# A graph-transformer layer: where VectorE takes up the gathered batches, and where GpSimd computes powers

### What does this kernel compute?

```python
xn = layernorm(x)                                    # x: 6250 x 256
# GNN branch: for the first 6250 edges, rows of xt are gathered by edge
xt = (xn @ weight).reshape(-1, 4, 64)
alpha = softmax(leaky_relu(alpha_l[row] + alpha_r[col], 0.01), axis=1)
gnn = tile(einsum('nh,nhd->nd', alpha[:n], xt[col[:n]]), 4)
# mix branch: linear attention, gated
q, k, v = split(xn @ Wqkv);  k = softmax(k, over all nodes)
context = einsum('bnhd,bnhv->bhdv', k, v)            # needs every node
gate = sigmoid(gelu(ln(xn) @ Wg1 + bg1) @ Wg2 + bg2)
mix = (q @ context) * gate @ Wproj + bproj
x = x + gnn + mix
# expert layer: 8 experts, 256 -> 1024 -> 256, the two best per node
probs = softmax(ln(x) @ Wr + br);  top_p, top_idx = top_k(probs, 2)
x = x + sum(weights * expert(top_idx, ln(x)))
```

### What was edited?

The dictionaries that place the batches' logits, exponentials, mixing and additions are set anew. `head_logits(5)` moves from ahead of the context chain to behind it, and `alphas(5)` into unit 0; `add_rows(4)` and `add_rows(5)` stand ahead of the chain where `add_rows(3)` stood. In the units, additions are placed by a dictionary of their own (`B_ADD`) instead of in each unit. `BEFORE_GATHER` has GpSimd compute powers for 1 and 3 units ahead of batches 8 and 9, instead of 2 and 4. `second(0)` moves from the end of unit 6 to right behind the gating of unit 7. SyncE's load of `b2` moves behind the first stores and loads of the expert stage.

```diff
--- before.py
+++ after.py
@@ -227,15 +227,16 @@
         rs_ready = {t: batch_of[t] + 1 for t in range(NT)}
 
         A1B_LOGITS, A1B_ALPHA, A1B_MIX = {24: 0, 38: 1}, {27: 0, 41: 1}, {30: 0}
-        A2_LOGITS, A2_ALPHA, A2_MIX = {3: 2, 7: 3, 12: 4}, {3: 2, 7: 3, 12: 4}, {1: 1, 5: 2, 9: 3}
+        A2_LOGITS, A2_ALPHA, A2_MIX = {4: 2, 9: 3, 12: 4}, {4: 2, 9: 3, 12: 4}, {2: 1, 5: 2, 10: 3}
         A2_ADD = {11: 1}
-        BEFORE_GATHER = {8: 2, 9: 4}
-        B_LOGITS, B_ALPHA, B_MIX = {0: 6, 3: 7, 4: 8, 7: 9}, {1: 6, 4: 7, 5: 8, 8: 9}, {0: 5, 1: 6, 4: 7, 5: 8, 8: 9}
-
-        SCALED = [0, 0, 0, 0, 1, 2, 3, 4, 5, 7, 9, 10, 11, 12, 13, 14]
-
-
-        FIRST, SECOND, COUNTED, PLACED, LISTED = {6: 0, 11: 1}, {6: 0, 12: 1}, {7: 0, 13: 1}, {7: 0, 14: 1}, {10: 0}
+        BEFORE_GATHER = {8: 1, 9: 3}
+        B_LOGITS, B_ALPHA, B_MIX = {0: 6, 2: 7, 4: 8, 5: 9}, {0: 5, 1: 6, 3: 7, 5: 8, 6: 9}, {0: 5, 1: 6, 3: 7, 5: 8, 6: 9}
+        B_ADD = {2: 6, 4: 7, 8: 9, 9: NB}
+
+        SCALED = [0, 0, 0, 0, 1, 3, 3, 4, 5, 7, 9, 10, 11, 12, 13, 14]
+
+
+        FIRST, SECOND, COUNTED, PLACED, LISTED = {6: 0, 11: 1}, {7: 0, 12: 1}, {7: 0, 13: 1}, {7: 0, 14: 1}, {10: 0}
 
         def stored(b, j):
             return 16 * len([v for v in range(NU) if UNITS[v][0] < b and v % 2 == j])
@@ -332,11 +333,6 @@
                     sp.wait_ge(s_list, 1)
                     fetch_w1(0, 0)
                     fetch_w1(1, 1)
-                if u == 13:
-                    for j in range(2):
-                        sp.wait_ge(b_outd[j], stored(36, j))
-                    sp.wait_ge(b_xf, 36)
-                    sp.dma_start(b2_all, b2).then_inc(l_b2, 16)
                 if u == NU + 1:
                     for t in range(2, 4):
                         store(t, t - 2, 1)
@@ -350,6 +346,10 @@
                     for t in range(2):
                         store(t, t, 0)
                         load(t, t, 0)
+                    for j in range(2):
+                        sp.wait_ge(b_outd[j], stored(36, j))
+                    sp.wait_ge(b_xf, 36)
+                    sp.dma_start(b2_all, b2).then_inc(l_b2, 16)
 
             def step_w(s, u, h):
                 fetch_w1(s + 2, u)
@@ -673,7 +673,6 @@
                 nc.scalar.activation(kall[:, a * C:b * C], kall[:, a * C:b * C], ACT.Exp).then_inc(k_exp, 1)
                 if i in A2_ALPHA:
                     alphas(A2_ALPHA[i])
-            alphas(5)
             act.wait_ge(p_dve, DV["half"])
             act.wait_ge(c_tr, 1)
             nc.scalar.copy(c2T[:, 0, :], bank[6][:, 0:C]).then_inc(c_c2T, 1)
@@ -964,9 +963,9 @@
                     head_mix(A2_MIX[i])
                 if i in A2_ADD:
                     add_rows(A2_ADD[i])
-            add_rows(3)
+            add_rows(4)
             head_mix(4)
-            head_logits(5)
+            add_rows(5)
 
 
             dve.wait_ge(k_ctx, NT)
@@ -988,6 +987,7 @@
                                                op0=ALU.mult, op1=ALU.mult).then_inc(c_bd, 1)
             dve.wait_ge(c_m1, 1)
             nc.vector.tensor_copy(m1[:, 1, :], bank[3][:, 0:C]).then_inc(c_m1c, 1)
+            head_logits(5)
 
             def gated(u):
                 a, b = UNITS[u]
@@ -1147,8 +1147,8 @@
             for u in range(NU + 2):
                 if u < NU:
                     gated(u)
-                if u == 0:
-                    add_rows((UNITS[0][1] - 1) // EB + 1)
+                if u in SECOND:
+                    second(SECOND[u])
                 if u == NU + 1:
                     turn(0, 0, 0)
                     turn(1, 1, 0)
@@ -1158,18 +1158,14 @@
                     for t in range(*UNITS[u - 1]):
                         new_rows(t)
                     scales2(u - 1)
-                    if u < 9:
-                        add_rows((UNITS[u][1] - 1) // EB + 1)
                 if u in B_MIX:
                     head_mix(B_MIX[u])
-                if u == 9:
-                    add_rows(NB)
+                if u in B_ADD:
+                    add_rows(B_ADD[u])
                 if u in B_LOGITS:
                     head_logits(B_LOGITS[u])
                 if u in FIRST:
                     first(FIRST[u])
-                if u in SECOND:
-                    second(SECOND[u])
                 if u in PLACED:
                     place(PLACED[u])
                 if u in LISTED:
```

### What did one profiled run look like?

The page is one execution under the profiler, slowest core; times in us unless marked ns, Lnnn a source line. Parts: engine busy times, 40 slices in busy tenths (PEclk is TensorE's granted clock), DMA queues, the critical chain, the costliest instruction groups (busy, mean ns, idle before and its releaser), DMA issues.

```text
span 1107.0 us, 25005 instructions
## 1 busy us (share of the span) xinstructions
PE 1051.3 (95%) x6224; PEld 913.6 (83%) x6225; DVE 368.5 (33%) x1158; ACT 494.9 (45%) x1423; POOL 577.0 (52%) x582
## 2 busy tenths in 40 slices
PE   8999988798985999999999999999999999999996
PEld 6667877454555899899999999999999999999995
DVE  5562575467862552112111111111111111111111
ACT  2656631244455565344444444444444444444441
POOL 2554778574755765776674444333344444444322
PEclk9999989799996999999999999999999999999998
DMA  9323223265486777877788877777777877777772
GB/s 286 117 79 105 51 56 94 71 191 178 142 283 212 202 224 201 241 224 209 217 251 231 227 227 221 222 224 226 226 227 227 226 223 224 223 224 223 223 210 34
DMA packets 150632, 213.17 MB, mean 193 GB/s; under 512 B 77120, under 2 KB 130368, under 8 KB 136000
## 3 DMA queue, kind: packets, MB, share of 16 engines
q1 hardware_dynamic: 121888, 176.26, 50.8%
q0 software_dynamic: 27456, 36.39, 15.1%
q10 hardware_dynamic: 1248, 0.08, 0.1%
HBM read 164.01 MB, written 48.66 MB: 192 GB/s over the span
## 4 chain that ended last, share of the span: by engine, by line
PE 73%; DMA 7%; POOL 6%; DVE 6%; issue 5%; ACT 1%; DVEq 1%; POOLq 1%; SPq 0%; ACTq 0%
PE bank L1448 29%; PE bank L1459 28%; PE bank L1239 10%; PE bank L1328 4%; POOL slots L492 2%; POOL RING L474 2%; DMA RING<-x4p,GM 1%; POOL RING L477 1%; DMA rows_out<-RING,GM 1%; PE bank L1234 1%; DMA X<-slots 1%; PE bank L1371 1%; POOL RING L522 1%; DMA rows_out<-X 1%; ACT KX L696 1%
## 5 line engine op out<-in xcount | busy, mean ns | idle before, releaser
L752 ACT ACTIVATE HGT<-bank,GM 128x128 f32<-128x128 f32 x840 | 228.1, 383 | 367.3 <-PE bank L1448 367.2
L1459 PE MATMUL bank<-KX,HGT 128*128 x1680 | 379.9, 379 | 0.2 <-ACT HGT L752 0.2
L1459 PEld LDWEIGHTS bank<-KX,HGT 128*128 128x128 f32 x1680 | 311.3, 190 | 38.4 <-issue 0.4
L534 POOL DMA_INDIRECT rows_out<-RING,GM x105 | 167.7, 1598 | 272.0 <-DMA rows_out<-RING,GM 127.5
L1448 PEld LDWEIGHTS bank<-RING,GM 128*128 128x128 f32 x1696 | 199.8, 194 | 16.4 <-issue 14.0
L1448 PE MATMUL bank<-RING,GM 128*128 128x128 f32 x1696 | 200.9, 277 | 12.3 <-issue 11.4
L1448 PEld LDWEIGHTS bank<-RING,X 128*128 128x128 f32 x1664 | 193.7, 192 | 6.9 <-issue 4.4
L1448 PE MATMUL bank<-RING,X 128*128 128x128 f32 x1664 | 194.4, 275 | 3.3 <-issue 3.3
L1182 DVE TENSOR_TENSOR RING<-bank,X 128x256 f32<-128x256 f32 x105 | 44.6, 425 | 355.2 <-PE bank L1459 291.4
L522 POOL DMA_INDIRECT RING<-x4p,GM x105 | 105.6, 1005 | 87.5 <-POOL GM L519 73.5
L721 ACT ACTIVATE RING<-RING,GM 128x128 f32<-128x128 f32 x210 | 108.5, 641 | 27.4 <-DVE RING L1145 27.4
(11 more groups left out here) (232 smaller groups left out, 848.9 us busy)
## 6 DMA issues: line engine op xcount, KB each, us to landing
GM<-w_in SPq DMA_DIRECT2D x53, 1024.0 KB
X<-w_in SPq DMA_DIRECT2D x52, 1024.0 KB
regroup<-RING SPq DMA_DIRECT2D x105, 128.0 KB
RING<-regroup SPq DMA_DIRECT2D x105, 128.0 KB
KX<-w_in SPq DMA_DIRECT2D x8, 1024.0 KB, 5.7
xt_table<-KX SPq DMA_DIRECT2D x7, 1036.0 KB, 4.6
X<-x_in SPq DMA_DIRECT2D x6, 896.0 KB, 10.9
rows_out<-X SPq DMA_DIRECT2D x7, 512.0 KB, 3.5
```

The source lines that it names most:

```text
L534: nc.gpsimd.indirect_dma_start(out=out, out_offset=bass.IndirectOffsetOnAxis(ap=idx[:, 2 + u:3 + u], axis=0), in_=yw[:, u, :], in_offset=N ...
L752: last = nc.scalar.activation(hidT[:, u, c * P:(c + 1) * P], bank[4 + 2 * u + c // HC][:, ds(c % HC * P, P)], ACT.Gelu, bias=b1_sb[:, ds(e ...
L1459: mm = nc.tensor.matmul(bank[1 + u][:, 0:C], hidT[:, u, c * P:(c + 1) * P], w2_all[:, ds(e * (2 * HC * C) + c * C, C)], start=(c == 0), st ...
```

### How long did it take before?

| what | value |
|---|---|
| time, median of 3 | 1106.29 us (1105.6 to 1108.14) |
| the profiled execution | 1108.8 us, span 1107.0 us, mean granted clock 0.973 |
| busy over the span: TensorE / VectorE / ScalarE / GpSimd | 95% / 33% / 45% / 52% |
| chain that ended last, by engine | TensorE 73%, DMA 7%, GpSimd 6%, VectorE 6%, issue 5% |
| of it, the expert stage's two matmul lines (L1448, L1459) | 29% and 28% |
| TensorE busy from 175 to 200 us, granted clock | 16.58 of 25 us, 0.86 |
| TensorE busy from 250 to 275 us, granted clock | 20.34 of 25 us, 0.93 |
| TensorE busy from 325 to 350 us, granted clock | 9.71 of 25 us, 0.66 |

### Did it help?

About level: a run takes 0.38% less time than it did.

The changed kernel takes 1102.34 us, median of 7 (1099.73 to 1105.24), against 1106.29 us before (1105.6 to 1108.14): ratio 0.9962, 95% interval 0.9946 to 0.9977. It is faster by 4 us, where 13 were forecast, and outside the range of 1086 to 1100 us. The profiled executions were 1108.8 us before and 1102.09 us after; the one of before lies 2.5 us over its median, so their difference of 6.7 us overstates the gain.

The account below looks back on a forecast made before the run. The prediction took waits through VectorE to bound the stretch changed, and TensorE the expert stage. It summed 8 + 1 + 5 = 14 us saved, less 1 us for gather waits, to 1093 us, range 1086 to 1100.

Parts of the forecast that it names:

- The chain's start: Context chain ahead of the first mixing product: starts at about 189 to 190 instead of 197 us, saving 7 to 8.
- a faster first product: First mixing product after the context chain, 5.95 us against 3.70 later: 1 to 2 us of its slowness saved.
- The later gathers aren't the new limit: GpSimd's eighth gather, waiting 7.89 us for batch 5's mixing, moves forward by as much, so later gathers don't limit.
- a small wait: Batch 6's logits, taken up in the first unit, will wait a little; no separate size given.
- One microsecond had been set aside for new waits: New waits on gathers: 1 us taken off the summed saving of 14 us.
- Unit 7: forecast 5 us saved: Around unit 7, TensorE's idle for VectorE's routing and a slow mixing product: about 5 us saved.
- batch 9's mixing beside the first choice: Unit 6 gets this added work, so only about 5 of some 10 us around unit 7 count as saved.
- some 10: Loss around unit 7 in us: TensorE idles of 4.25 and 1.01, and a mixing product of 5.34 instead of 3.70.
- The expert stage shifts with the units: Expert stage, bound by TensorE, starts when routing's scatters and first gathers are done; both shift with the units.
- The strongest way to be slower: VectorE waits for batches 6, 8, 9 inside units, TensorE starves at lower clock; near 1112 us; chance of slower 0.03.

### Why was the prediction wrong?

**The main cause.** The context chain did start earlier, but most of that lead was lost in the units. VectorE takes its work in the order of its program, and the change has it take up the last GNN batch's logits in unit 5, when the gather is still under way. It stood 4.67 us there, then mixed that batch (3.2 us) ahead of the first expert choice, and so gated unit 7 late; TensorE idled 2.74 and then 5.91 us. With that batch alone put back into units 7 and 8, VectorE's wait and TensorE's gap of 2.74 us went, the gap ahead of the routing's counting product (its first matmul, in unit 7) was 0.47 us, and the kernel took 1096.4 us instead of 1102.3. That VectorE gated unit 6 (258.54 us) only behind this wait agrees with the Trainium skill, page "PSUM — Partial Sum Buffer", section "Engine vs sequencer instructions": the queues of ScalarE, VectorE and GpSimd are strictly first in, first out.

**The chain's start: right in direction and nearly in size.** Forecast were 7 to 8 us from moving batch 5's logits behind the chain, and 1 to 2 us more from a faster first product. Counted from the first gather, the first mixing product came 7.0 us earlier. The second part did not come: the product took 6.62 us, before 5.95. Two additions that the change put ahead of the chain held VectorE until 192.04 us, where 189 to 190 had been forecast; that is 2.9 us past the end of the context product (144.49 + 44.62 = 189.11). TensorE idled 2.21 us and ran the chain's products slowly. With these two additions moved behind the chain (on top of the last batch put back) TensorE had no such gap, and the product took 3.70 us; with the logits alone moved it took 3.70 us as well and came 9.9 us earlier than before.

**"The later gathers aren't the new limit": the step that failed.** It was argued from GpSimd's eighth gather (batch 7) moving forward with the chain, and it did, its idle falling from 7.89 to 0.56 us. But VectorE's work moved forward more than the gathers behind it could. GpSimd issues them one after another, and the idle ahead of the eighth and the last batch, 7.89 and 2.97 us before, was nearly all that could be taken out; 0.56 us was left. The last gather ended its issue at 256.4 us (255.50 + 0.94), against 262.9 us before (261.96 + 0.94): 6.5 us earlier. VectorE came to that batch 24 us earlier, at 253.1 us (257.79 - 4.67) against 277.3. It waited 0.99, 1.63 and 4.67 us for the last three batches, where it had waited for none of them before. For batch 6, where the prediction expected a small wait, there was none. All its waits for gathers together were 21.7 us before and 19.6 us after. One microsecond had been set aside for new waits; the place of the last batch alone cost 5.9 us by medians (1102.34 to 1096.43).

Ahead of that batch's gathers GpSimd still computed the powers of two units, for 4.12 us, nearly as long as VectorE then waited. In the kernel before, GpSimd stood 2.97 us for a slot of the ring behind such powers, so there they cost the gather nothing. What the kernel takes with these powers behind the gathers was not tried, so how much of the wait is theirs stays open.

**Unit 7: forecast 5 us saved, none was.** That the second expert choice moved behind unit 7's gating, and that an addition and the last logits left the unit, was set against "batch 9's mixing beside the first choice". The batch's wait was left out of that sum. The loss itself was put too high: the three parts named for it (4.25 and 1.01 us of idle, and a product of 5.34 instead of 3.70 us) come to 6.9 us and not to "some 10". TensorE's idle ahead of the counting product rose from 4.25 to 5.91 us, with 2.74 us in the unit before, and the mixing product behind it took 5.94 us (5.34 before); the 1.01 us went. With only the mixing put back to unit 8, and the wait kept, unit 7's gating followed unit 6's by 6.7 us, against 9.8 in the changed kernel and 10.8 before, and the kernel took 1100.6 us. So the rearranged unit is shorter without the mixing, and, by medians and roughly, the mixing cost about 2 us and the wait with its logits about 4.

**The expert stage shifts with the units: held.** From the first gather, the first expert product came 3.3 us earlier than before in the changed kernel and 10.5 us earlier with the last batch put back; the medians fell by 4 and by 10.6 us (1107.02 to 1096.43 on that chip). SyncE's moved load of `b2`, of which the prediction took no account, brought nothing: with it put back the kernel took 1102.1 us. From the first expert product to the end the profiles show 758.9 us before and 753.8 to 755.2 us in the changed kernel and the five others, also where only batch 5's logits were moved and the load stood as before. The profiled execution of before was itself 2.5 us over its median, so about half of that difference may belong to this one execution; what sets the rest was not tried.

**The strongest way to be slower** named the right place, waits for batches 6, 8 and 9 inside the units with TensorE slow behind each. It was batch 7 in place of batch 6, only the wait for batch 9 left TensorE idle, and the waits did not outweigh the lead.

### What carries over to other kernels?

When one wait ahead of an in-order engine is removed, list the next points at which that engine takes up data from the same source, and set their new times against the source's own schedule: a lead of the consumer that the producer does not share turns up as waits further on. Taking up a batch earlier helps only behind its arrival. Of the placements tried, the changed kernel with nothing but the last batch put back two units later had the lowest median, 1096.4 us; the intervals of the two next, 1097.4 and 1099.4 us, overlap with its own. A lead gained at one place is worth what is left of it at the next wait: moving two additions as well brought the first product 4.5 us forward and ended at 1097.4 us, no better than without. The sum of the waits does not tell the time: that kernel's VectorE stood 27.4 us for gathers, the slower kernel before 21.7.

### What did the runs show of the hardware that was not expected?

A short gap of TensorE ahead of a chain of small products can cost more than the gap. With 2.21 us of idle, in the changed kernel, the transposes took 1.11 us, the two products behind them 2.08 and 2.07 us and the first mixing product 6.62 us; with no gap ahead of the transposes (only batch 5's logits moved) 0.66, 1.16, 1.16 and 3.70 us. The sum of the differences is 0.45 + 0.92 + 0.91 + 2.92 = 5.2 us, more than twice the gap: TensorE ran at the lower of its two levels, 1.2 instead of 2.4 GHz, through most of the four. The granted clock was 0.52 from 193.2 to 206.8 us with the gap, and 1.00 from 191 to 200 us without it. In three kernels the cost hardly depends on the gap's length. With the load of `b2` put back the gap was 0.82 us, and the same four cost 4.3 us more than without one (0.38 + 0.92 + 2.97):

```profile
192.39 0.66 PE L1393 MATMUL bank<-ident,KX 128*128 128x128 f32 x4 [0.82 <-DVE KX L977]
193.56 1.54 PE L1399 MATMUL bank<-wa,wk_sb 128*128 128x128 f32 x8 [0.52 <-ACT wk_sb L679]
195.80 2.08 PE L1406 MATMUL bank<-KX,wqT_sb 128*128 128x128 f32 x8 [0.70 <-DVE KX L987]
198.40 6.67 PE L1236 MATMUL bank<-KX 128*128 128x512 f32 x8 [0.52 <-DVE KX L990]
```

In the kernel before, with a gap of 7.98 us, they cost 4.5 us more (1.11, 2.08, 2.08 and 5.95 us).

In the stretch from 264 to 278 us of the changed kernel, around the gap of 5.91 us, the mean granted clock was 0.75 (the fields are the stretch and its length, busy time and instructions of TensorE, its weight loads, VectorE, ScalarE and GpSimd, then the clock, the DMA share and GB/s):

```profile
264.00:278.00 14.00, 8.09 (x20) 4.45 (x19) 11.81 (x50) 4.91 (x14) 1.63 (x1) 0.75 0.34 127
```

The Trainium skill, page "TensorE: Matmul & The Clock Gate", section "What's actually happening", puts it so: "the default state is throttled, and activity releases the throttle." The trace agrees in that the slow products stand behind gaps of TensorE: the mixing product after the slow one of 6.62 us took its usual 2.85 us again. The length of a single gap does not settle it here: behind 2.74 us a mixing product of three tiles took its usual 2.85 us in the changed kernel, and behind 2.75 us 4.32 us in the kernel with only the last mixing late.
